# Attention outputs normalised before the transpose, and moved by transfers

**Profile.** One profiled execution on the slowest core, in us unless ns is written; L12 is line 12 of the kernel. 1 busy time (PEld: TensorE's weight loads), 2 busy tenths in 40 slices (PEclk: granted clock), 3 DMA queues, 4 the chain that ended last, 5 costly groups with the idle time before them and its releaser, 6 DMA issues.

```text
span 943.7 us, 19295 instructions
## 1 busy us (share of the span) xinstructions
PE 869.0 (92%) x6867; PEld 683.5 (72%) x6867; DVE 571.4 (61%) x1120; ACT 522.1 (55%) x786; POOL 417.7 (44%) x632
## 2 busy tenths in 40 slices
PE   6997998989898999889897999999899999999993
PEld 5895654454545454469885888888799999999992
DVE  3774766677776767559655456444356566566552
ACT  3441365666666666778732333333267777777761
POOL 4320244443433444482005758311558177079751
PEclk9997799999999999999798999999999999999997
DMA  9567454544343434200001233101531332211420
GB/s 323 201 246 189 146 150 136 162 119 129 110 127 102 132 109 114 81 2 2 1 1 64 98 112 133 53 23 39 168 136 45 131 128 99 77 45 42 138 97 12
DMA packets 55706, 99.70 MB, mean 106 GB/s; under 512 B 9661, under 2 KB 34494, under 8 KB 54720
## 3 DMA queue, kind: packets, MB, share of 16 engines
q1 hardware_dynamic: 49072, 68.01, 23.6%
q0 software_dynamic: 6544, 30.45, 9.2%
HBM read 58.51 MB, written 40.18 MB: 105 GB/s over the span
## 4 chain that ended last, share of the span: by engine, by line
PE 83%; DVE 11%; DMA 2%; issue 1%; ACT 1%; SPq 0%; POOL 0%; POOLq 0%; DVEq 0%; ACTq 0%
PE ps L1345 15%; PE ps L1277 12%; PE ps L1216 9%; PE ps L1172 6%; PE ps L1202 5%; PE ps L1073 5%; DVE negmax L879 4%; DVE negmax L881 4%; PE ps L1355 3%; PE ps L1356 3%; PE ps L1330 3%; PE ps L1358 2%; PE ps L1126 2%; PE ps L1231 2%; PE ps L1081 2%; PE ps L1301 2%
## 5 line engine op out<-in xcount | busy, mean ns | idle before, releaser
L718 ACT ACTIVATE arena<-ps 128x1024 f32<-128x1024 f32 (+1 forms) x192 | 169.0, 881 | 116.1 <-PE ps L1202 113.0
L879 DVE TENSOR_REDUCE negmax<-ps 128x2 f32<-128x768 f32 (+1 forms) x128 | 137.0, 1090 | 77.4 <-PE ps L1177 77.3
L1345 PE MATMUL ps<-w_split,xh 128*128 x456 | 124.8, 382 | 0.2 <-issue 0.2
L1202 PE MATMUL ps<-q_st,k_st 50*128 50x256 f32 (+3 forms) x512 | 92.5, 386 | 26.7 <-DVE negmax L881 17.8
L1277 PE MATMUL ps<-sx_hi,w_split 128*128 128x512 f32 x320 | 102.4, 402 | 9.9 <-DVE sx_lo L966 9.9
L1172 PE MATMUL ps<-k_st,q_st 48*128 48x256 f32 (+3 forms) x512 | 101.3, 402 | 6.3 <-DMA k_st<-qk_parts 6.2
L1172 PEld LDWEIGHTS ps<-k_st,q_st 48*128 48x128 f32 x512 | 54.0, 190 | 67.2 <-issue 62.5
L572 POOL TENSOR_TENSOR idle<-zeros 128x1 f32<-128x1 f32 x128 | 24.6, 192 | 172.9 <-ACT arena L718 172.5
L1345 PEld LDWEIGHTS ps<-w_split,xh 128*128 128x128 f32 x456 | 82.4, 188 | 13.1 <-issue 0.7
L1216 PE MATMUL ps<-arena 128*32 128x512 f32 (+3 forms) x1024 | 89.8, 446 | 0.0
L574 POOL TENSOR_SCALAR_AFFINE_SELECT arena<-arena 128x512 f32<-128x512 f32 x128 | 81.2, 634 | 0.3 <-issue 0.2
(11 more groups left out here) (179 smaller groups left out, 2093.6 us busy)
## 6 DMA issues: line engine op xcount, KB each, us to landing
qk_parts<-parts SPq DMA_DIRECT2D x32, 512.0 KB, 2.8
raw<-in_w_sets POOLq DMA_DIRECT2D x7, 2176.0 KB, 9.2
q_st<-qk_parts SPq DMA_DIRECT2D x64, 128.0 KB, 2.5
k_st<-qk_parts SPq DMA_DIRECT2D x64, 128.0 KB, 2.8
arena<-rows_rest SPq DMA_DIRECT2D x38, 129.0 KB, 2.1
arena<-rows_in SPq DMA_DIRECT2D x38, 128.0 KB, 2.5
arena<-in_x SPq DMA_DIRECT2D x8, 512.0 KB, 7.7
q_st<-qk_parts SPq DMA_DIRECT2D x64, 64.0 KB, 2.6
```

The costliest lines, as they stand in the source:

```text
L718: act.activation(dst, ps[:, s_slot(s):s_slot(s) + 2, 0:n * w], ACT.Exp, scale=SCALE).then_inc(exped, 1)
L879: v.tensor_reduce(nm[:, :, r, i:i + 1], src, AX_X, ALU.max, negate=True).then_inc(max_found, 1)
L1202: mm = pe.matmul(ps[:, s_slot(s) + f, r * w:(r + 1) * w], k_st[q][rows, r0 + r, j * P:(j + 1) * P], q_st[q][rows, r0 + r, j * P:S], start= ...
L1345: mm = pe.matmul(up_banks[:, a:b], xp[:, k], w_split[:, bass.ds(at + low + k * UP + a, b - a)], start=k == 0 and i == 0, stop=k == KD - 1 ...
```

**Starting point.**

- time, three runs: 945.48 us median (942.39 to 945.94)
- the profiled execution: 945.64 us, its span 943.7 us
- PE, DVE, ACT, POOL busy: 92%, 61%, 55%, 44%
- chain that ended last: PE 83%, DVE 11%, DMA 2%, ACT 1%
- 140 to 410 us (attention): PE 245.0, DVE 180.1, ACT 172.3, POOL 114.3 us busy, granted clock 1.00
- 410 to 445 us (output projection): PE 33.2, DVE 30.2, ACT 28.0, POOL 19.5 us busy, clock 1.00
- 445 to 490 us: PE 42.2, DVE 27.0, ACT 29.4, POOL 0 us busy, clock 0.89
- L1231, transposes of a quad's output: x128, 273 ns of one, starts from 122.0 to 411.0 us
- L865, output multiplication, 128x256: x32, 425 ns
- L1117, transposes of the output tiles: x64, 273 ns; a round lasts about 1.6 us
- L838, low part, 128x256: x32, 392 ns on DVE
- L516 and L520, weight split, 128x544: 8 of each for the shared set, 1.09 and 1.35 us on POOL, from 408.5 to 427.5 us

**Task.**

```python
scores = jnp.einsum('bhsd,bhtd->bhst', q, k) * scale
scores = jnp.where(causal, -jnp.inf, scores)
attn = jax.nn.softmax(scores, axis=-1)
out = jnp.einsum('bhst,bhtd->bhsd', attn, v)
out = out.transpose(0, 2, 1, 3).reshape(B, S, N_HEADS * D_V)
return out @ w_o + b_o
...
x = _layernorm(x + attention(x))
x = _layernorm(x + expert_layer(x))
```

**Change tried.** After the copy of a quad's output, VectorE spreads the denominators over the rows of their head with a stream shuffle and takes the reciprocal of the whole 128x512 tile; GpSimd multiplies. Four transfers, one for each head, put the result into `res` with the features in the rows, and the transposes on both sides go. GpSimd takes the low parts in the output projection and splits the shared expert's weights in pieces between them. The rows for sorted tokens are filled in 16 steps in place of 32, and the first three stacks are loaded before the last early batch is stored.

```diff
--- before.py
+++ after.py
@@ -131,6 +131,11 @@
         probs = [carve(QH * (S - j * P)).rearrange("p (h n) -> p h n", h=QH) for j in range(NT)]
         o_sb = carve(S)
 
+        place[0] = 0
+        den = carve(S)
+        o_norm = [carve(S) for _ in range(2)]
+        assert place[0] <= SLOT
+
         RING = 5
         place[0] = SCRATCH
         attT_hi, attT_lo = ([carve_r(f"attT_{part}{i}", D)[:].rearrange("p (k n) -> p k n", k=KD) for i in range(RING)]
...
@@ -326,8 +330,8 @@
         S_DONE = {1: 0, 3: 1, 4: 2, 5: 3}
         PV_STEPS = ((S_LAG + 5, 0, 0, S), (S_LAG + 6, 1, P, S),
                     (S_LAG + 8, 2, 2 * P, S), (S_LAG + 8, 3, 3 * P, S))
-        O_COPY, O_TURN, O_KEEP = S_LAG + 9, S_LAG + 9, S_LAG + 11
-        STEPS = UNITS + O_KEEP - U + 1
+        O_COPY, O_SPREAD, O_TURN, O_NORM = S_LAG + 9, S_LAG + 10, S_LAG + 11, S_LAG + 12
+        STEPS = UNITS + O_NORM - U + 1
 
         def m_slot(s):
             return 2 * (2 * s % 3 if s >= S_LAG else s % 2)
...
@@ -433,20 +437,30 @@
                                  ).then_inc(m_placed, 16)
 
             def fill(g):
-                first, last = g * RT // QUADS, (g + 1) * RT // QUADS
+                first, last = (i * RT // (QUADS // 2) for i in (g, g + 1))
                 for dst, w in ((rows_in, D), (rows_rest, RW)):
                     rows = dst[first * P:last * P].rearrange("(t p) c -> p t c", p=P)
                     sp.dma_start(rows, template[:, 0:w].unsqueeze(1).broadcast_to([P, last - first, w])
                                  ).then_inc(zero_rows, 16)
 
-            for b in range(B - 1):
+            for b in range(LATE):
+                if b == LATE - 1:
+                    sp.wait_ge(ones_rows, NQ)
+
+                    for m in range(4):
+                        sp.wait_ge(parts_stored[m], 16)
+                    for g in range(NQ - 1):
+                        load_stack(g)
                 store_batch(b)
-            sp.wait_ge(ones_rows, NQ)
-
-            for m in range(4):
-                sp.wait_ge(parts_stored[m], 16)
-            for g in range(NQ - 1):
-                load_stack(g)
+            def place_out(g):
+                b, q = divmod(g, NQ)
+                sp.wait_ge(o_normed, g + 1)
+                for h in range(QH):
+                    to = q % 2 * HALF + h * DH
+                    sp.dma_start(res[to:to + DH, b * NT:(b + 1) * NT, q // 2 * P:(q // 2 + 1) * P],
+                                 o_norm[g % 2][32 * h:32 * h + DH].rearrange("d (t n) -> d t n", t=NT)
+                                 ).then_inc(att_in[b][g % 2], 16)
+
             sp.wait_ge(template_made, 2)
             for g in range(QUADS):
                 place_max(g)
...
@@ -459,7 +473,12 @@
                         for m in range(4):
                             sp.wait_ge(parts_stored[m], 16 * (n // NQ + 1))
                     load_stack(n)
-                fill(g)
+                if g % 2 == 0:
+                    fill(g // 2)
+                if g >= 2:
+                    place_out(g - 2)
+            for g in range(QUADS - 2, QUADS):
+                place_out(g)
 
 
             sp.wait_ge(sx_low, KD * B)
...
@@ -572,6 +588,12 @@
                     pool.tensor_tensor(idle[:], zeros[:, 0:1], zeros[:, 0:1], ALU.add)
                     diagonal = probs[j][:, :, 0:P]
                     pool.affine_select(diagonal, diagonal, [[0, QH], [1, P]], ALU.is_ge, 0.0, 0, -1).then_inc(masked, 1)
+                if (g := quad_at(s, O_NORM)) is not None:
+                    pool.wait_ge(den_turned, g + 1)
+
+                    if g >= 2:
+                        pool.wait_ge(att_in[(g - 2) // NQ][g % 2], 16 * QH * ((g - 2) % NQ // 2 + 1))
+                    pool.tensor_tensor(o_norm[g % 2], o_sb, den, ALU.mult).then_inc(o_normed, 1)
                 if (g := quad_at(s, U - 1)) is not None:
 
                     pool.wait_ge(max_found, U * (g + 1))
...
@@ -585,8 +607,40 @@
                     pool.wait_ge(m_step, g + 1)
                     pool.tensor_tensor(split[:, :, 1], nm, split[:, :, 0].bitcast(F32), ALU.subtract).then_inc(m_split, 1)
 
-            rounds(step)
-            split_set(0)
+            def residual(at):
+                if (T := at(LOW_LAG)) is not None:
+                    pool.wait_ge(attT_copied, T + 1)
+                    pool.tensor_tensor(attT_lo[T % RING], res[:, T, 0:D].rearrange("p (k n) -> p k n", k=KD),
+                                       attT_hi[T % RING].bitcast(F32), ALU.subtract).then_inc(attT_low, 1)
+
+            rounds(step, residual)
+            def split_shared(i):
+                a, b = (n * SLOT // CUTS for n in (i % CUTS, i % CUTS + 1))
+                high, low = w_split[:, a:b], w_split[:, SLOT + a:SLOT + b]
+                if i == 0:
+                    pool.wait_ge(shared_in, 16 * CUTS)
+                    pool.wait_ge(o_normed, QUADS)
+                    for n in range(2):
+                        pool.wait_ge(att_in[B - 1][n], 16 * QH * NQ // 2)
+                if i == CUTS:
+                    pool.wait_ge(split_step, 1)
+                if i < CUTS:
+                    some = pool.tensor_tensor(high, raw_shared[:, a:b], zeros[:, 0:1].broadcast_to([P, b - a]), ALU.add)
+                else:
+                    some = pool.tensor_tensor(low, raw_shared[:, a:b], high.bitcast(F32), ALU.subtract)
+                if i == CUTS - 1:
+                    some.then_inc(split_step, 1)
+                if i == 2 * CUTS - 1:
+                    some.then_inc(split_done, 1)
+
+            def rest(at):
+                residual(at)
+                if (T := at(LOW_LAG)) is not None and T >= LOGIT_LAG:
+                    n = TT - LOGIT_LAG
+                    for i in range((T - LOGIT_LAG) * 2 * CUTS // n, (T - LOGIT_LAG + 1) * 2 * CUTS // n):
+                        split_shared(i)
+
+            tile_rounds(rest)
 
 
             pool.iota(route[3], [[0, TT], [-1, E]], E + 1, 0, allow_small_or_imprecise_dtypes=True).then_inc(iotas_made, 1)
...
@@ -678,8 +732,11 @@
                     act.wait_ge(var_made, T + 1)
                     act.activation(std[r][:], stats[r][:, 7:8], ACT.Sqrt, bias=eps[:]).then_inc(std_made, 1)
                 if (T := at(0)) is not None:
-                    act.wait_ge(att_turned, T + 1)
-                    act.activation(attT_hi[T % RING], ps[:, T % 2, 0:D].rearrange("p (k n) -> p k n", k=KD), ACT.Copy
+                    for i in range(2):
+                        act.wait_ge(att_in[T // NT][i], 16 * QH * NQ // 2)
+
+                    wait(act, out_projected, T - RING + 1)
+                    act.activation(attT_hi[T % RING], res[:, T, 0:D].rearrange("p (k n) -> p k n", k=KD), ACT.Copy
                                    ).then_inc(attT_copied, 1)
                 if (T := at(NORM_LAG)) is not None:
 
...
@@ -705,7 +762,7 @@
                     act.activation(m_rows[:], ps[0:NPART * QH * NT, 7, 0:P], ACT.Copy).then_inc(m_copied, 1)
                 if (g := quad_at(s, O_COPY)) is not None:
                     act.wait_ge(pv_done, NT * (g + 1))
-                    wait(act, o_turned, g)
+                    wait(act, o_normed, g)
                     act.activation(o_sb, ps[:, 6], ACT.Copy).then_inc(o_copied, 1)
                 if gu := unit(s, S_LAG):
                     g, u = gu
...
@@ -833,10 +890,6 @@
                     st = stats[T % RING]
                     v.wait_ge(stats_made, T + 1)
                     v.bn_aggr(st[:, 6:8], st[:, 0:6]).then_inc(var_made, 1)
-                if (T := at(LOW_LAG)) is not None:
-                    v.wait_ge(attT_copied, T + 1)
-                    v.tensor_tensor(attT_lo[T % RING], ps[:, T % 2, 0:D].rearrange("p (k n) -> p k n", k=KD),
-                                    attT_hi[T % RING].bitcast(F32), ALU.subtract).then_inc(attT_low, 1)
                 old = at(NORM_LAG)
                 if old is not None:
                     r = old % RING
...
@@ -855,16 +908,14 @@
 
 
             def step(s):
-                if (g := quad_at(s, O_KEEP)) is not None:
-                    bb, q = divmod(g, NQ)
-                    v.wait_ge(o_turned, g + 1)
-                    o = ps[:, 7].rearrange("p (t h d) -> p t h d", t=NT, h=QH)
-                    v.reciprocal(rden[:].rearrange("p (t h) -> p t h", t=NT), o[:, :, :, DH]).then_inc(rden_made, 1)
-                    v.wait_ge(rden_made, g + 1)
-                    dst = res[:, NT * bb:NT * (bb + 1), q * QH * DH:(q + 1) * QH * DH]
-                    v.tensor_tensor(dst.rearrange("p t (h d) -> p t h d", h=QH), o[:, :, :, 0:DH],
-                                    rden[:].rearrange("p (t h) -> p t h", t=NT).unsqueeze(3)
-                                    .broadcast_to([P, NT, QH, DH]), ALU.mult).then_inc(att_kept, 1)
+                if (g := quad_at(s, O_SPREAD)) is not None:
+                    v.wait_ge(o_copied, g + 1)
+
+                    wait(v, o_normed, g)
```

(35 more changed lines are left out.)

**Predicted.** The prediction took TensorE and VectorE to alternate in attention, with GpSimd limiting the output rounds. It summed 945.5 + 60 (reciprocal) - 8 (earlier loads) - 4 (output rounds, net) = 993 us, range 967 to 1012.

**After the run.** Run time went up by 15.2%.

The changed kernel took 1092.27 us (median of 4, 1087.59 to 1094.43) against 945.71 us before: a ratio of 1.1524, 95% interval 1.1472 to 1.1577. It is slower, by 147 us, and beyond the forecast range of 967 to 1012 us. The profiled execution has a span of 1085.5 us against 943.7. Executions of one kernel can fall into a slower state; that happened once here, in one of four of the run with the copy (1111.97 us), and that one is left out of its time.

What follows compares the result with a forecast made beforehand.

Steps and rivals of the forecast that it cites:

- The reciprocal's length: Ahead of an attention quad's sixth maximum: 512 elements a partition at some 6.5 ns each, about 3.4 us.
- Its price of 2 us a quad: In attention: the 3.4 us reciprocal less 0.67 us replaced and about 0.6 us slack leaves about 2 us a quad.
- the term for attention: Attention quads: about 2 us more in each of some 30 quads, +60 us.
- The forecast's quad of 9.4 us: Attention before the change: a quad lasts about 9.4 us, from 31 periods of transposes starting 122.0 to 411.0 us.
- No gain from the transposes: Fifth step of a quad: a 0.6 us shuffle fills VectorE's 0.66 us wait, losing the transposes' 0.7 us gain.
- -8 us ahead of attention: Before attention: earlier stack loads remove the 6.2 us stall and some half-clock stretch behind it, -8 us.
- -5 us in the output rounds: Output projection: TensorE loses two transposes of a 1.6 us round, GpSimd limits at about 1.4 us; -5 us, 1 to 2 given back.
- The way to the other side: Wide reciprocal in attention streams an element a cycle, about 0.6 us; kernel ends near 935 us; chance of faster 0.09.

**Why the prediction was right in direction and wrong in size.**

**The main cause.** The change made the kernel 147 us slower, above all because TensorE's granted clock stayed at 0.50 (1.2 GHz) from about 107 us until some 540 us, through nearly all of attention, where the kernel before had 1.00 from about 120 us to the end of attention. A quad of attention (a batch and four heads) took 14.36 us in place of 9.57. The same changed kernel with twelve useless transposes in each quad, laid into TensorE's wait for the reciprocal, had a clock of 0.91 to 0.96, quads of 11.54 us where the clock did not dip, and took 1025.64 us: 67 us less, with more work. So at least 14.36 - 11.54 = 2.82 us a quad, 79 us over 28 quads, belong to the clock, and at most 1.98 us a quad, 55 us, to the wide reciprocal's own length at full clock.

**The reciprocal's length: right.** The forecast took 6.5 ns an element from the reciprocals of 1, 16 and 32 elements, 3.4 us for 512; it measured 3.34. A copy of the same 128x512 tile took 0.417 us, an eighth. The Trainium skill, "VectorE: DVE Perf Modes", section "First, the fixed hardware budget", says that the reciprocal is an iterative divide with a repeat count of 8; the trace fits it: 3.34 us are 8.0 times the copy.

**Its price of 2 us a quad: right at full clock, and not what was paid.** At full clock it was at most 11.54 - 9.57 = 1.98 us. The forecast took 0.6 us of slack and 0.67 us of replaced work off the 3.4, and that holds. But the sum, 60 us for 30 quads, used TensorE durations of the kernel before, all from a stretch at full clock. This is the step that failed: the term for attention lets TensorE run on at full clock, and the sum has none for the clock falling, though the profile of before showed a clock of 0.50 behind the stall ahead of attention and again from about 108 to 117 us. What was paid for 28 quads was 134 us, with TensorE at 0.50. (The forecast's quad of 9.4 us is also a little off: 31 periods from 122.0 to 411.0 us are 9.32 us each, and the 28 full ones last 9.57; no term hangs on it.)

**What holds the clock down.** Two parts of the change can do it, each without the other. With the reciprocal replaced by a copy, but the four transposes of a quad still gone, 21 quads took 13.73 us each at a clock of 0.50. With those four transposes put back, as useless work in the old place, most quads took 9.56 us and the clock was 0.99 from 215 to 400 us (on another chip, where the kernel before took 946.85 us against 950.39). And the kernel before with nothing but the wide reciprocal added, transposes kept, went to 0.50 with short returns, and took 1143.15 us; there the old reciprocal and multiplication, 0.6 us, still stood behind the new one, so its wait was that much longer than in the changed kernel. The clock can stay at half without one long wait: with the copy there was none. The changed kernel with the reciprocal cut into three pieces over three steps (1069.18 us, quads of 13.73 us, clock 0.50) adds nothing to this, since the transposes are missing there too. The runs fit a loop that either less TensorE work or more waiting in a quad can bring to half clock; not shown is whether the four transposes would be enough beside the reciprocal in the changed kernel, where twelve were. The earlier loads, the shuffle, the transfers and the multiplication on GpSimd were all present with the copy and four transposes and did not prevent the full clock.

**The order of the two costs matters.** Taken from the changed kernel at half clock, the reciprocal is worth only 0.63 us a quad (14.36 against 13.73 with a copy in its place), because TensorE, at half speed, is the limit and fills most of the time in which VectorE divides. Taking the reciprocal away alone therefore did not repair the kernel.

**No gain from the transposes: right.** The forecast said that a shuffle would take the 0.66 us in which VectorE waited, so that the 0.7 us that TensorE saves would bring nothing. The shuffle took 0.72 us (forecast 0.6), and the quad without reciprocal at full clock took 9.43 us against 9.57: 0.13 us gained. What the transposes were worth was not their time but the work they gave TensorE.

**-8 us ahead of attention: wrong.** The forecast took it from loading the first stacks before the last early batch is stored. The stall of 6.2 us went and attention began at 78.3 in place of 84.0 us, but the batch was now stored after 24 loads, from 79.4 us on. ScalarE waited 9.27 us for that transfer, until 84.34; VectorE waited for ScalarE, TensorE 3.28 us for VectorE until 86.7, and the clock fell there all the same. 4.3 us were left at the start of the first quad's sixth maximum (92.0 against 96.3) and 0.9 us at the first output.

**-5 us in the output rounds: wrong.** It was +10.2 us from the last full quads to the shared expert: 6.9 us ahead of the copy of the last quad's output, since the last quads ran at half clock too, and 3.3 us behind it. At full clock a round of the output projection, which lost two transposes, fell only from 1.60 to 1.53 us, where the forecast had 1.4. The last reciprocal stood in VectorE's way between 554.3 and 557.6, where TensorE was busy for 2.17 of 5 us; the clock then was 0.50 from about 560 to 571, with rounds of 2.5 us. GpSimd, forecast as the limit, was busy for 20.46 of 24 us in the later rounds, so it was near its limit but not at it; it waited 1.5 us for the last transfers, as forecast.

**The way to the other side** (a reciprocal as fast as a plain pass, about 0.6 us, and a kernel near 935 us) did not happen, and with the 0.417 us copy in its place the kernel would not have come there either: its attention was at half clock as well.

Open: why the clock did not come back while TensorE was recorded as busy for 39.9 of 40 us, and why, with the copy in place of the reciprocal, it came back at about 416 us. In that run it fell again after stretches in which TensorE, at full clock, waited in its quad (busy for 2.1 to 2.3 of 3 us), yet one such stretch (2.15 of 3 us, from 446 us) was not followed by a fall. No run here separates what decides.

**What to carry to other kernels.**

A TensorE duration holds only for the clock at which it was read. Before taking work from TensorE, or adding a wait for it, in a loop whose profile already shows the clock dipping, price the loop at half clock too: here, without the reciprocal, that alone was 4.3 us a quad (13.73 against 9.43). And read an operation's cost per element from two or three widths before making it wider; three rows gave the 3.34 us to within 2%.

**What the runs showed of the hardware.**

- Useless work made a kernel faster: twelve 128x128 transposes a quad, 1092.27 to 1025.64 us. The Trainium skill, "TensorE: Matmul & The Clock Gate", section "What's actually happening", says that "the default state is throttled, and activity releases the throttle". This run agrees with it.
- The changed kernel with a copy in place of the reciprocal does not fit it as read from busy time: TensorE was recorded as busy for 39.89 of 40 us (200 to 240 us) at a clock of 0.50, and stayed there for some 300 us. The measurement decides: a full busy share in the profile does not say that the clock will rise.
- At half clock not everything doubles: eight P·V matmuls took 1.93 us against 1.07, four transposes 1.11 against 0.66, a quad 13.73 against 9.43 us.
- VectorE's reciprocal took 3.34 us for 128x512 in float32, its shuffle 0.72, its copy 0.42; GpSimd's multiplication of that tile took 1.28 us.
